# Macaron block on eight cores: a gate/up sweep ahead of the down products, exactness sums moved, warm-ups regrouped

**Profiler page.** How to read it: one execution, slowest core, us unless ns; L and a number is a source line. 1 busy time by engine, 2 the same in 40 slices (tenths; PEclk the granted TensorE clock), 3 DMA queues, 4 the chain that set the end, 5 groups by cost and what they waited for, 6 DMA issues and landing times.

```text
span 140.6 us, 2303 instructions; the slowest of 8 cores (137.7 to 140.6 us)
## 1 busy us (share of the span) xinstructions
PE 125.9 (90%) x823; PEld 85.0 (60%) x823; DVE 84.4 (60%) x244; ACT 69.3 (49%) x169; POOL 16.2 (12%) x28
## 2 busy tenths in 40 slices
PE   6937979999999978879999999979999899979993
PEld 2315668823577544368843567738996557548992
DVE  0197169267662646668897798476434687658321
ACT  3026238683345040429594333417866266418960
POOL 0077000000100160350000000030000400030000
PEclk9995599999999999999999999999999999999999
DMA  3999999999999980000000000000000000000001
GB/s 99 251 290 327 349 334 337 337 344 322 379 327 344 350 315 0 0 0 0 0 5 0 0 0 7 0 5 0 5 0 0 0 0 7 0 5 5 0 0 37
DMA packets 2461, 16.80 MB, mean 119 GB/s; under 512 B 272, under 2 KB 784, under 8 KB 1040
## 3 DMA queue, kind: packets, MB, share of 16 engines
q1 hardware_dynamic: 1872, 13.60, 29.6%
q0 software_dynamic: 144, 2.62, 5.3%
q10 hardware_dynamic: 432, 0.40, 1.2%
HBM read 16.49 MB, written 0.13 MB: 118 GB/s over the span
## 4 chain that ended last, share of the span: by engine, by line
PE 65%; DVE 16%; ACT 7%; DMA 4%; POOL 4%; issue 3%; POOLq 0%; DVEq 0%; ACTq 0%
PE ps L540 12%; PE ps L427 10%; PE ps L325 9%; PE ps L463 7%; PE ps L451 6%; PE ps L392 4%; PE ps L368 4%; DMA disp<-in_slot_embeds 4%; ACT disp_t L664 3%; PE ps L585 3%; PE ps L571 2%; ACT silu_out L767 2%; DVE differs L917 2%; POOL rstd_f L267 1%; DVE slot_stat L865 1%
## 5 line engine op out<-in xcount | busy, mean ns | idle before, releaser
L331 PE MATMUL ps<-zeros 128*128 128x512 bf16 x62 | 18.5, 445 | 1.2 <-DVE zeros L922 1.2
L427 PE MATMUL ps<-wx,slots_t 128*64 128x512 f32 x64 | 16.4, 609 | 0.5 <-DVE gate_up L965 0.2
L736 ACT COPY hmid_t<-ps 128x256 f32<-128x256 f32 x16 | 6.0, 373 | 17.3 <-PE ps L325 17.3
L965 DVE SCALAR_TENSOR_TENSOR gate_up<-ps,rz_s,wx 128x512 f32<-128x512 f32 x16 | 11.8, 746 | 3.0 <-PE ps L427 3.0
L540 PE MATMUL ps<-act_hi,ffw_hi 128*128 128x256 f32 x64 | 12.3, 292 | 0.6 <-ACT act_hi L771 0.6
L331 PEld LDWEIGHTS ps<-zeros 128*128 128x128 bf16 x62 | 6.8, 112 | 8.8 <-issue 4.1
L368 PE MATMUL ps<-zt,slot_t 128*128 128x256 f32 x32 | 9.4, 452 | 2.5 <-ACT slot_t L695 1.0
L664 ACT ACTIVATE disp_t<-ps,negmax_s 128x256 f32<-128x256 f32 x16 | 7.4, 478 | 7.6 <-DVE negmax_s L888 7.6
L540 PE MATMUL ps<-act_lo,ffw_hi 128*128 128x256 f32 x64 | 11.1, 280 | 0.0
L463 PE MATMUL ps<-eout,comb 128*128 128x129 f32 x64 | 11.0, 298 | 0.0
L1050 DVE TENSOR_TENSOR act_lo<-act_whole,act_hi 128x256 fp32r<-128x256 f32 x16 | 6.8, 423 | 6.2 <-ACT act_whole L786 5.6
(11 more groups left out here) (175 smaller groups left out, 224.9 us busy)
## 6 DMA issues: line engine op xcount, KB each, us to landing
wx<-in_wx SPq DMA_DIRECT2D x8, 1088.0 KB, 19.4
ffw<-in_ffw SPq DMA_DIRECT2D x1, 2816.0 KB, 42.2
ffw_hi<-in_ffw POOLq DMA_DIRECT2D x1, 2560.0 KB, 15.3
late<-in_late SPq DMA_DIRECT2D x1, 1186.0 KB, 31.1
disp<-in_slot_embeds SPq DMA_DIRECT2D x2, 256.0 KB, 6.0
first<-in_first ACTq DMA_DIRECT2D x1, 194.5 KB, 5.9
norm_rows<-in_norm_rows ACTq DMA_DIRECT2D x1, 128.0 KB, 6.5
out<-first SPq DMA_DIRECT2D x1, 64.0 KB, 1.6
```

The costliest lines, as they stand in the source:

```text
L331: pe.matmul(ps[:, bank, :], zeros[:, 0:P], zeros[:], start=True, stop=True, skip_group_check=True)
L427: mm = pe.matmul(ps[e * SLOTS:e * SLOTS + SLOTS, 4 + t % 2, :], slots_t[:, t * P + e * SLOTS:t * P + e * SLOTS + SLOTS], wx[:, t, e * EW:e ...
L965: dve.scalar_tensor_tensor(gate_up[:, t % LEAD, :], ps[:, 4 + t % 2, :], rz_s[:, t:t + 1], wx[:, t, W_BIAS:W_DOWN], ALU.mult, ALU.add)\
```

**Starting point.**

| | us |
|---|---|
| timed, median of 3 (lowest to highest) | 144.51 (143.52 to 149.54) |
| profiled execution: span of the slowest core | 140.6 |
| profiled execution: spans of all cores | 137.7 to 140.6 |
| PE busy | 125.9 (90%) |
| DVE busy | 84.4 (60%) |
| ACT busy | 69.3 (49%) |
| POOL busy | 16.2 (12%) |

**Task.**

```python
x = x + 0.5 * moe(layernorm(x))          # stage m0
x = x + linear_attention(layernorm(x))   # la
x = x + 0.5 * moe(layernorm(x))          # m1, the same weights
x = x + 0.5 * ffn(layernorm(x))          # f0
x = x + favor_attention(layernorm(x))    # fa
x = x + 0.5 * ffn(layernorm(x))          # f1

def moe(x):                     # 16 experts, 64 slots each, hidden 256
    x = affine_layernorm(x)
    logits = x @ slot_vectors.T
    dispatch, combine = softmax_over_tokens(logits), softmax_over_slots(logits)
    slots = dispatch.T @ x
    gate, up = gelu(slots @ Wg + bg), slots @ Wu + bu
    return combine @ ((gate * up) @ Wd + bd)

def ffn(h):                     # ternary weights, hidden 512
    h = silu(h @ w1 * s1) * (h @ w2 * s2)
    h = gelu(h @ h1 * t1); h = gelu(h @ h2 * t2)
    return h @ w3 * s3
```

**Change tried.**

- Mixture weights come in two tensors: gate/up weights and biases of all eight pairs first, then the down weights in two loads. The order of the work becomes: all eight gate/up pairs in a sweep over four PSUM banks, then hidden turns, down products and combinations by groups of two pairs; the combination of token tile 0 is completed before that of tile 1 is begun. GELU, mixing, the copy of the turned hidden tile and the bias of the expert output each take two pairs at once.
- The exactness test reads the low 16 bits of the weights: six pieces as sums on ScalarE (one in the linear attention, five in the second mixture block), two as maxima on VectorE.
- The linear attention's keys, queries and values are made one token tile at a time. The statistics of token tile 0 stand ahead of the residual addition of tile 1 at each hand-over.
- The last FFN product goes through its (part, token tile) steps in a new order.
- The jump between the two forms of the FFN stands ahead of the warm-ups, which are now inside it; the flag is loaded once.
- The opening warm-ups: 18 together become 14, then 5 after the tokens have landed, then 3 after their variance.

```diff
-WARM = {"start": 18, "slots": 2, "m0": 10, ...}
+WARM = {"start": 14, "landed": 5, "variance": 3, "slots": 2, "m0": 10, ...}
+LAST_ORDER = ((0, 0), (0, 1), (1, 0), (1, 1), (2, 0), (3, 0), (2, 1), (3, 1))
...
                     keep_clock(0, WARM["start"])
                     pe.wait_ge(sem("ld_first"), 16)
-                    turn_tokens(st, (4, 5))
+                    keep_clock(0, WARM["landed"])
+                    pe.wait_ge(sem("m0_var"), PER)
+                    keep_clock(0, WARM["variance"])
+                    turn_tokens(st, TURN_BANK[st])
                     turn_slot_rows(0)
...
-                for t in range(LEAD):
-                    gate_and_up(t)
-                for t in range(ST):
-                    turn_hidden(t)
-                    if t + LEAD < ST:
-                        gate_and_up(t + LEAD)
-                    if t >= 1:
-                        down(t - 1)
-                    if t >= 2:
-                        combine(t - 2)
-                down(ST - 1)
-                combine(ST - 2)
+                for t in range(ST):
+                    gate_and_up(t)
+                turn_hidden(0)
+                turn_hidden(1)
+                down(0)
+                down(1)
+                turn_hidden(2)
+                combine(0, 0)
+                turn_hidden(3)
+                combine(0, 1)
+                down(2)
+                down(3)
                 if st == "m1":
+                    pe.wait_ge(*reached(f"{st}_biased", ST))
                     pe.wait_ge(sem("inexact_max"), 1)
-                    turn(ps[0:1, 0, 0:P], inexact_max[:, 0:1]).then_inc(sem("inexact_turned"), 1)
-                combine(ST - 1)
-                keep_clock(2, WARM[st])
+                    turn(ps[0:1, INEXACT_BANK, 0:P], inexact_max[:, 0:1]).then_inc(sem("inexact_turned"), 1)
+                combine(0, 2)
+                combine(0, 3)
+                for p in range(BANKS_L - 1):
+                    combine(1, p)
+                combine(1, BANKS_L - 1)
+                if st == "m0":
+                    keep_clock(2, WARM[st])
...
             def linear_attention_tensor(st):
-                turn_tokens(st, (0, 7))
+                for i in range(PER):
+                    pe.wait_ge(*reached(f"{st}_z", i + 1))
+                    turn(ps[:, LA_TURN[i], 0:P], z[st][:, i, :]).then_inc(sem(f"{st}_zturned"), 1)
+                    pe.wait_ge(sem(f"{st}_zt"), i + 1)
+                    pe.matmul(ps[:, LA_KEYS[i], 0:P], la_zt[:, half(i)], wqkv[:, D:2 * D], start=True, stop=True).then_inc(sem(f"{st}_keys"), 1)
+                    pe.matmul(ps[:, LA_QUERIES[i], 0:P], wqkv[:, 0:D], la_zt[:, half(i)], start=True, stop=True).then_inc(sem(f"{st}_queries"), 1)
+                    pe.matmul(ps[:, LA_TURN[i], 0:P], la_zt[:, half(i)], wqkv[:, 2 * D:3 * D], start=True, stop=True).then_inc(sem(f"{st}_values"), 1)
...
                 def network(exact):
-                    turn_tokens(st, (6, 7))
+                    keep_clock(2, WARM[BEFORE[st]])
+                    turn_tokens(st, TURN_BANK[st])
...
-                for k in range(HK):
+                for k, i in LAST_ORDER:
                     pe.wait_ge(*reached(f"{st}_whole2", k + 1))
-                    for i in range(PER):
-                        mm = pe.matmul(ps[:, i, 0:D], act_whole[:, 2, k, half(i)], ffw[:, H2 + k * D:H2 + k * D + D], start=k == 0, stop=k == HK - 1)
+                    mm = pe.matmul(ps[:, i, 0:D], act_whole[:, 2, k, half(i)], ffw[:, H2 + k * D:H2 + k * D + D], start=k == 0, stop=k == HK - 1)
...
+            def low_half_sum(u):
+                ...
+                act.activation(differs[:], low_halves[:, u * LOW:u * LOW + LOW, 0], ACT.Identity, accum_out=inexact_sum[:, u:u + 1])\
+                    .then_inc(sem("inexact_sum"), 1)
...
-                dve.scalar_tensor_tensor(differs[:], ffw[:, part], 1.0, as32(ffw_hi[:, part]), ALU.mult, ALU.not_equal,
-                                         accum_out=inexact_sum[:, u:u + 1]).then_inc(sem("inexact_sum"), 1)
+                dve.tensor_reduce(inexact_sum[:, u:u + 1], low_halves[:, u * LOW:u * LOW + LOW, 0], AX_X, ALU.max)\
+                    .then_inc(sem("inexact_dve"), 1)
...
                 if st == "m1":
-                    for u in range(1, ST - len(CHECKS)):
-                        inexact_weights(u)
-                for t in range(LEAD - 2):
+                    for u in range(ACT_SUMS, ST):
+                        low_half_maximum(u)
+                for t in range(3):
                     biased(t)
                 mix(0)
-                biased(LEAD - 2)
-                for t in range(ST):
-                    ...
+                biased(3)
+                biased(4)
+                mix(1)
+                biased(5)
+                biased(6)
+                mix(2)
+                biased(7)
+                experts_out(0)
+                mix(3)
+                experts_out(1)
...
+                go = Steps(f"{st}_moments")
+                mixed_in("m0", 0)
+                moments(st, 0, go)
+                mixed_in("m0", 1)
+                moments(st, 1, go)
+                scale_rows(st, 0)
+                scale_rows(st, 1)
```

More of the change, by code:

```diff
@@ L30 @@
 BANKS_L = ST // 2
-EW = 3 * FE
-W_BIAS, W_DOWN, PAIR = 2 * EW, 2 * EW + 2 * FE, 2 * EW + 2 * FE + D
+GW = 2 * FE
+GATES, DOWNS = 3 * GW, 5 * D
 HEADS, HD = 16, 8
@@ L56 @@
 SUM_BANK = (7, 5, 7, 5)
+GATE_BANK = (4, 6, 7, 5)
+HID_BANK = (0, 1)
+DOWN_BANK = (2, 3)
+MIX_BANK = (4, 6)
+INEXACT_BANK = 7
+ACT_SUMS = 6
 ROWS_BY = ("PPAA", "VVAA")
 TOKENS = PER * D
-CHECKS = (2, 3, 5, 6)
-LEAD = 4
-WARM = {"start": 18, "slots": 2, "m0": 10, "la_features": 2, "la_kv": 2, "la_sums": 3, "la": 0, "m1": 10, "f0": 4, "fa_sums": 3, "fa": 8}
+LA_TURN = (0, 7)
+LA_KEYS = (1, 2)
+LA_QUERIES = (3, 5)
+TURN_BANK = {"m0": (4, 5), "m1": (4, 5), "f0": (7, 5), "fa": (6, 7), "f1": (6, 7)}
+WARM = {"start": 14, "landed": 5, "variance": 3, "slots": 2, "m0": 10, "la_features": 2, "la_kv": 2, "la_sums": 3, "la": 0, "m1": 10, "f0": 4, "fa_sums": 3, "fa": 8}
 STAGES = ("m0", "la", "m1", "f0", "fa", "f1")
@@ L253, in _ @@
             for t in range(ST):
-                sp.dma_start(wx[:, t, :], ins["wx"][t]).then_inc(sem(f"ld_pair{t}"), 16)
+                sp.dma_start(w_gate[:, t, :], ins["w_gate"][t]).then_inc(sem(f"ld_gate{t}"), 16)
+            for h in range(2):
+                sp.dma_start(w_down[:, h * SH:h * SH + SH, :].rearrange("p t c -> p (t c)"), ins["w_down"][h]).then_inc(sem(f"ld_down{h}"), 16)
             sp.dma_start(late[:], ins["late"]).then_inc(sem("ld_late"), 16)
@@ L429, in gate_and_up, with turn_hidden @@
                     mm.then_inc(sem(f"{st}_gate_up"), 1)
[L431 to L434, removed]
-                    else:
-                        pe.wait_ge(*reached(f"{st}_hmid_t", t - 1))
-                    for f in range(2):
-                        mm = turn(ps[:, t % 2, half(f)], hmid[:, t % 2, half(f)])
+                def turn_hidden(p):
+                    pe.wait_ge(*reached(f"{st}_hmid", p + 1))
+                    if p < 2:
+                        pe.wait_ge(*reached(f"{st}_comb", p + 1))
+                    else:
+                        pe.wait_ge(*reached(f"{st}_hmid_t", p - 1))
+                    for h in range(2):
+                        for f in range(2):
+                            mm = turn(ps[:, HID_BANK[p % 2], h * FE + f * P:h * FE + f * P + P], gate_up[:, 2 * p + h, FE + f * P:FE + f * P + P])
@@ L439, in turn_hidden @@
                     mm.then_inc(sem(f"{st}_hturned"), 1)
[L441 to L444, removed]
-                    else:
[L446 to L452, removed]
-                    mm.then_inc(sem(f"{st}_down"), 1)
@@ L455, in combine, with down @@
[L455 to L459, removed]
+                def down(p):
+                    pe.wait_ge(*reached(f"{st}_hmid_t", p + 1))
+                    if st == "m0":
+                        pe.wait_ge(sem(f"ld_down{p // 2}"), 16)
+                    if p < 2:
+                        pe.wait_ge(*reached(f"{st}_comb", p + 3))
+                    else:
+                        pe.wait_ge(*reached(f"{st}_eout", p - 1))
+                    for h in range(2):
+                        for f in range(2):
+                            for e in range(2):
+                                rows = slice(e * SLOTS, e * SLOTS + SLOTS)
+                                at, of = (2 * e + f) * D, h * FE + f * P + e * SLOTS
+                                mm = pe.matmul(ps[rows, DOWN_BANK[p % 2], half(h)], hmid_t[:, p, of:of + SLOTS], w_down[:, 2 * p + h, at:at + D],
+                                               start=f == 0, stop=f == 1, skip_group_check=True)
+                    mm.then_inc(sem(f"{st}_down"), 1)
@@ L467, in moe_tensor @@
-                for t in range(LEAD):
-                    gate_and_up(t)
-                for t in range(ST):
-                    turn_hidden(t)
```

(123 more changed lines are left out.)

216 lines of the change are left out of this document (116 added, 100 removed).

**Outcome.** Change in run time: -6.1%.

| | before | after |
|---|---|---|
| timed, median of 5 | 143.52 us | 134.28 us |
| lowest | 142.35 us | 133.31 us |
| ratio | | 0.939, 95% interval 0.936 to 0.942 |
| profiled execution, slowest core | 140.6 us | 132.5 us |

What follows compares the result with a forecast made beforehand. Almost the whole kernel was taken as one chain through TensorE, so only shortening it or its hand-overs helps. 1.5 + 0.8 + 1.0 + 0.4 - 0.6 = 3.1 us, so 144.5 becomes 141.4 us, range 139.2 to 144.2.

Steps and rivals of the forecast that it cites:

- The step that failed: In the mixture blocks: down products lose their overlap with gate/up products and the grouped pipeline adds bubbles; 0.3 us lost per block.
- lose their overlap with the gate/up products: In the mixture blocks: down products no longer overlap gate/up products; with bubbles, 0.3 us lost per block, 0.6 us in all.
- The bubbles that the prediction also feared: In the mixture blocks: the grouped pipeline adds bubbles; counted within the 0.3 us lost per block.
- The opening: At the kernel's start: three warm-up groups fill TensorE's idle gap of over 2 us; slowest core gains about 1.5 us.
- The linear attention by halves: Behind the mixture blocks: first token half complete about 2.5 us before the second, linear attention runs by halves; 1.0 us gained.
- The exactness sums: On VectorE: fewer exactness sums of 0.78 us gain 0.4 us, since TensorE waited only about that long.
- The last product's order and the halves at hand-overs: Last FFN product finishes its first half earlier, overlapping VectorE's work: 0.2 us at the end, 0.3 us at each of two hand-overs.
- The prediction had counted 0 for this one: Hand-over behind the second mixture block: warm-ups still hold TensorE for 2.32 us, so no gain there.
- an instruction fetch exposed by the jump: Rival, in front of the warm-ups: with gate-sweep stalls and clock dips elsewhere, 146.5 us; slower by over 2% given 0.06.
- the sweep stalling on VectorE's biases: Rival, in the gate sweep: with an exposed instruction fetch and clock dips, 146.5 us; slower by over 2% given 0.06.

**Why the prediction was wrong.**

The direction was right; the size was not. Forecast were 3.1 us; the median went from 143.52 to 134.28 us, and the ratio of 0.939 (0.936 to 0.942) puts the gain at 8.8 us.

**The main cause: TensorE changes less often between products on all 128 columns of its array and products on 64.** Before, each pair of experts went turn, gate/up, down, combination, so TensorE changed form twice a pair. After, eight gate/up pairs run as one sweep and the down products in two groups of four pairs. The two mixture blocks fell from 19.63 and 19.75 us to 17.16 us each on the slowest cores, 5.06 of the 8.10 us by which the slowest core's span fell. A round of down products, combination and turn took 0.59 + 0.64 + 0.22 = 1.45 us before, and 0.475 + 0.47 + 0.22 = 1.17 us after. With six more changes of form put into each block of the changed kernel (three each way), at unchanged products and batches, the second block grew by 1.00 us on all cores and the time went to 136.5 to 137.0 us: 0.33 us for a change and back. In TensorE's order the second block of before enters the 128-column form 10 times and leaves it 9 times between its first gate/up product and its last combination, after only 3 and 2 times: 7 x 0.33 = 2.3 us, an estimate. Another 0.35 us comes from the beginning of the gate/up sweep (below). Together that is 2.65 us, against the block's 2.59 us. So of the 8.1 us of span the changes of form make up some 4.6 us in the two blocks.

**The step that failed.** The prediction booked a loss of 0.3 us in each block, because the down products would "lose their overlap with the gate/up products". No row was given for it, but the trace of the kernel before has a difference that looks like it: the down products of a pair (L451) took 0.44 us right behind gate/up products (L427) and 0.59 us behind turns (L325).

```profile
81.30 1.01 PE ps L427 x4
82.31 0.44 PE ps L451 x8
...
83.39 0.22 PE ps L325 x2
83.61 0.59 PE ps L451 x8
```

The extra 0.15 us is no lost overlap but the change of form ahead of the group: in the changed kernel 32 down passes, with no gate/up product near, took 1.90 us, which is four times 0.44 us and one change. The same two numbers, read as "what form stands ahead of this group", would have given the gain. The bubbles that the prediction also feared are small: in the second block TensorE waits once, for 0.24 us, ahead of its first down products. So where the prediction had 0.3 us lost in each block, the blocks gained 2.47 and 2.59 us, and the fewer changes of form were a term that it did not have.

**Loads first.** The prediction gave the new order of loads no term. For the kernel before that holds: with the new order alone the ratio was 1.005 (0.997 to 1.013). But the sweep can't do without it: with the old order in the changed kernel the first block ended at 47.8 to 49.5 us instead of 40.2 to 42.1 us, and the two cores that can be compared had spans of 137.4 and 138.9 us, against at most 132.5 us. With the new order alone the waits for weights only moved, to the first down product (1.0 to 2.7 us on five cores). The parts of this change don't add up one by one.

**The opening.** Forecast 1.5 us on the slowest core; the slowest cores' first gate/up product came 2.62 us earlier (27.49 to 24.87 us). Part of that is luck of the profiled execution: over four with one group of opening warm-ups the last core came at 26.9 to 27.7 us, over four with three groups at 24.9 to 25.9 us. With the 18 warm-ups together again and TensorE's stream at the same length, three late cores were back at 27.3 to 27.7 us and the time at 135.4 us, 1.1 us more, on another chip and with no interval. The mechanism was right in the main: TensorE idled 2.2 us behind its warm-ups before, and the clock was granted at 0.50, its 1.2 GHz level, between 13 and 17 us. It isn't cured: the changed kernel's slowest core idled 1.51 us there and had a mean of 0.61 between 10 and 13 us, and other cores with the three groups lost clock after waits of only 0.7 to 0.8 us. What decides it for a single core stays open.

**The linear attention by halves.** Forecast 1.0 us. The stretch from the first block's last combination to the second block's first logit product fell from at least 13.70 to 13.07 us where nothing hindered it, 0.63 us; on the slowest core it rose from 13.71 to 13.93 us. The change had put an exactness sum of ScalarE there, and it waited for the load of the FFN weights, which landed at 53.74 us. The copy of the next block's tokens stood behind it. With that sum moved behind the copy, all cores took 13.07 us, but the time didn't show it. No run takes the halves alone away, so the 0.63 us is not split further.

**The exactness sums.** Forecast 0.4 us. Between the first and the second two pairs of the gate/up sweep passed 2.11 us in the second block, where VectorE's exactness pieces stand ahead of its work on the sweep, and 2.06 us in the first, which has none; after, two pairs take 7.02 / 4 = 1.76 us in both. So 0.3 us went in both blocks, and the exactness pieces cost at most the 0.05 us between them. The likely reason is that the sweep now has four PSUM banks instead of two and runs ahead of VectorE; no run takes the banks away, so this is argued and not shown.

**The last product's order and the halves at hand-overs.** Forecast 0.8 us, measured 0.17 us from the first FFN to the second and nothing at the end (12.6 to 12.7 us from the second FFN to TensorE's end in both kernels). Behind the first FFN the chain leaves TensorE after 12 passes of the last product instead of 14, but VectorE's steps for both halves, one behind the other, then take 2.23 us instead of 2.06. At the end VectorE has only one row operation (0.29 us) behind TensorE's last pass instead of two (0.52 us), but the chain now holds all 16 passes instead of 14. Where the halves are far apart, behind the second mixture block, it paid: token tile 0 is complete while eight combination products of tile 1 still run, and the hand-over fell from 3.72 to 3.11 us. The prediction had counted 0 for this one, as the warm-ups would hold TensorE; in fact they were through first, and the second token tile's turn still waited 0.15 us for VectorE behind them.

**The rivals.** The prediction named an instruction fetch exposed by the jump. Nothing like it came in the changed kernel, but it is near: with the two later groups of opening warm-ups taken out, 8 instructions and a wait fewer, seven of eight cores took 4.1 to 6.9 us for that hand-over instead of 3.1 us. It also named the sweep stalling on VectorE's biases; TensorE shows no wait inside the sweeps of the changed kernel on any core.

**What to carry to other kernels.**

Where products of two array forms alternate, compare a group's time with the same products in a long run, and put the difference down to the change of form; then group by form, not by data, as far as buffers and loads allow. An order of work and an order of loads belong together: undo either alone and judge both. When a warm-up or any filler is taken from an engine that jumps, keep its stream's length, or look at the idle time behind the jump. A load order that helps one order of work can move another's wait instead of removing it.

**What of the hardware was not expected.**

- A change from 128*128 to 128*64 and back cost TensorE 0.33 to 0.35 us with fp32 products of 128 columns: 8 passes took 0.59 instead of 0.44 us, 2 passes 0.42 instead of 0.22 us, and three more changes each way 1.00 us. Behind turns, which have the form of the combinations, four combination passes took 0.45 us, 0.11 us each.
- A wait of 3.41 us for weights cost more than itself: the granted clock had a mean of 0.66 between 30 and 38 us, with that wait and one of 1.07 us in it, and four passes took up to 1.98 instead of 0.88 us.
- Eight instructions and a wait fewer on TensorE, over 70 us ahead of a jump, moved the start of an instruction packet from 3.3 to 4.0 us before the last combination ended to 0.3 to 1.5 us before it on seven cores. There 1.1 to 2.28 us of standstill appeared behind the jump, and on two of them the ten warm-ups then took 3.8 to 3.9 instead of 2.3 us. That the packet is what the jump waited for is inferred from these times.
